# A selective scan's B spreads, its skip term and its middle split part are moved between the engines

### What is the reference?

```python
xc = silu(conv(x_in) + conv_b)
sel = einsum('ble,se->bls', xc, sel_w)
dt_in, Bm, Cm = sel[..., :R], sel[..., R:R+N], sel[..., R+N:]
dt = softplus(einsum('blr,er->ble', dt_in, dt_w) + dt_b)
dA = exp(dt[..., None] * A)
dBu = dt[..., None] * Bm[:, :, None, :] * xc[..., None]
# h = dA_t * h + dBu_t ;  y_t = sum over n of h * C_t
y = ys + D_param * xc
y = y * silu(z)
out = einsum('ble,de->bld', y, out_w)
```

### Which lines change?

TensorE's order around a GpSimd drive j: the spreads of j and of j - 1 both stand in front of the sum of that round (at k = j - 2), and the round after has a sum and no spread. D * xc becomes one more matmul in the sum, against the identity scaled by D (`skip`, made once by VectorE): for columns 0 to 511 at state 7, for the others at state 9 of each half. `Y_LATE` and the two operations L1153 and L1173 go; the multiply with silu(z) reads `y_sum`, or the banks for the second half. The late cast of the middle part goes from VectorE (behind scan 3) to ScalarE (behind decay 1).

```diff
-MIDDLE_LATE = 3
+SKIP_AT = (7, 9)
-Y_LATE = (NS + 4, NS + 6)
@@ TensorE, sum_states
+                    if n in SKIP_AT:
+                        pe.wait_ge(skip_ready, 1)
+                        c = SKIP_AT.index(n)
+                        mm(ps[:, 6 + c, :], skip[:, :], xc[:, g, c * CH:(c + 1) * CH], start=False, stop=False)
@@ TensorE, order of the stage
                 spread_b(0)
+                spread_b(1)
                 for k in range(2 * NS + LAG):
-                    if k + 1 < 2 * NS:
+                    if k + 2 in POOL_DRIVES:
+                        spread_b(k + 1)
+                        spread_b(k + 2)
+                    elif k and k + 1 < 2 * NS and k + 1 not in POOL_DRIVES:
                         spread_b(k + 1)
@@ ScalarE
                 decay(1)
+                act.wait_ge(sem["sel_read"], at(pair, "sel_read", 2))
+                act.activation(bc[D:P, 1, :], rest_of(1)[D:P], ACT.Copy).then_inc(sem["mid_late"], 1)
@@ VectorE, once
+            dve.tensor_scalar(skip[:, :], ident, v("D"), None, ALU.mult).then_inc(skip_ready, 1)
@@ VectorE, in the stage
-                    if k == MIDDLE_LATE:
-                        split_middle(1)
                     if k in LOW_LATE:
                         c = LOW_LATE.index(k)
+                        dve.wait_ge(sem["mid_late"], at(pair, "mid_late", 1))
                         split_low(1, slice(c * CH, (c + 1) * CH))
-                    if k in Y_LATE:
-                        c = Y_LATE.index(k)
-                        cols = slice(c * CH, (c + 1) * CH)
-                        dve.wait_ge(sem["y_copied"], at(pair, "y_copied", 1))
-                        dve.scalar_tensor_tensor(out=u[:, 0, cols], in0=xc[:, 0, cols], scalar=v("D"),
-                                                 in1=y_sum[:, cols], op0=ALU.mult, op1=ALU.add)\
-                           .then_inc(sem["y_read"], 1)
                     if k in Y_GATED:
-                        dve.wait_ge(sem["y_read"], at(pair, "y_read", c + 1))
-                        dve.tensor_tensor(u[:, 0, cols], u[:, 0, cols], zs[:, 0, cols], ALU.mult)\
+                        dve.wait_ge(sem["y_copied"], at(pair, "y_copied", 1))
+                        dve.tensor_tensor(u[:, 0, cols], y_sum[:, cols], zs[:, 0, cols], ALU.mult)\
@@ VectorE, end of the pair
-                    dve.scalar_tensor_tensor(out=u[:, 1, cols], in0=xc[:, 1, cols], scalar=v("D"),
-                                             in1=ps[:, 6 + c, :], op0=ALU.mult, op1=ALU.add).then_inc(sem["y_read"], 1)
-                    dve.wait_ge(sem["y_read"], at(pair, "y_read", NC + 1 + c))
-                    dve.tensor_tensor(u[:, 1, cols], u[:, 1, cols], zs[:, 1, cols], ALU.mult)\
+                    dve.tensor_tensor(u[:, 1, cols], ps[:, 6 + c, :], zs[:, 1, cols], ALU.mult)\
```

More of the change, by code:

```diff
@@ L67 @@
     xin_ps=NC, z_ps=NC, z_ready=2 * NC, xc_ready=2 * NC, sel_ps=2, dt_ps=2, sel_hi=2, sel_read=2, sel_split=1 + NC,
-    dt_read=2, dt_exp=2, dt_ln=2, dt_ready=1, dt_late=NN, u_ready=1, u_late=NN,
+    dt_read=2, dt_exp=2, dt_ln=2, dt_ready=1, dt_late=NN, mid_late=1, u_ready=1, u_late=NN,
     b_ps=2 * NS, dA_ready=2 * NS, dbu_ready=2 * NS - len(POOL_DRIVES), b_copied=len(POOL_DRIVES),
@@ L71 @@
     c_rows=2, c_stored=16 * 2, c_loaded0=16 * 11, c_loaded1=16 * 11, c_loaded2=16 * 10,
-    y_summed=2 * NS + 1, y_copied=1, y_read=2 * NC, gated_y=2 * NC,
+    y_summed=2 * NS + 1, y_copied=1, gated_y=2 * NC,
     logit_ps=1, top_diff=1, top_silu=1, gates_ready=1, gatesT_ps=1, gatesT_sb=1,
@@ L104, in build_tower @@
         padded = ctx.enter_context(nc.semaphore("padded"))
+        skip_ready = ctx.enter_context(nc.semaphore("skip_ready"))
         conv_folded = ctx.enter_context(nc.semaphore("conv_folded"))
@@ L122, in build_tower @@
         in_z = sb("in_z", [P, E])
+        skip = sb("skip", [P, E])
         in_x = sb("in_x", [P, LAGS, E])
@@ L286, in ffn_in, with rest_of @@
             return scratch[:, 2 * l + g]
+        def rest_of(g):
+            return scratch[:, 6] if g == 0 else y_sum
         SEL_BANK, DT_BANK = (0, 6), (2, 4)
@@ L1075, in _ @@
                 shrink(1)
-                def rest_of(g):
-                    return scratch[:, 6] if g == 0 else y_sum
                 def sel_rest(g):
@@ L1319 @@
 ACT_CHAIN = 16
-DVE_CHAIN = 32
+DVE_CHAIN = 31
 def kernel(**a):
```

### What did one profiled run look like?

The page is one execution under the profiler, slowest core; times in us unless marked ns, Lnnn a source line. Parts: engine busy times, 40 slices in busy tenths (PEclk is TensorE's granted clock), DMA queues, the critical chain, the costliest instruction groups (busy, mean ns, idle before and its releaser), DMA issues. The chain is left out here.

```text
span 1568.7 us, 16221 instructions
## 1 busy us (share of the span) xinstructions
PE 1318.0 (84%) x5498; PEld 559.8 (36%) x5514; DVE 1075.6 (69%) x1237; ACT 599.6 (38%) x883; POOL 468.9 (30%) x262
## 2 busy tenths in 40 slices
PE   6866699988976679998996768999999667899897
PEld 2222233346422233325632223332563222333265
DVE  2589965674558995567455898656736599865673
ACT  0444343244253434325425342532541634343344
POOL 3268800022007870002100886000300288500030
PEclk9979999997997999999898899999989789999997
DMA  8334420000013432000001343200000244220000
GB/s 246 110 109 148 146 60 10 1 1 1 14 44 117 140 132 68 1 0 1 1 14 57 120 151 104 69 1 1 1 1 14 70 133 142 91 52 0 1 2 14
DMA packets 43379, 93.63 MB, mean 60 GB/s; under 512 B 6786, under 2 KB 23970, under 8 KB 42786
## 3 DMA queue, kind: packets, MB, share of 16 engines
q1 hardware_dynamic: 42690, 88.25, 17.2%
q10 hardware_dynamic: 608, 4.34, 0.9%
HBM read 87.84 MB, written 4.73 MB: 59 GB/s over the span
## 5 line engine op out<-in xcount | busy, mean ns | idle before, releaser
L439 POOL TENSOR_TENSOR scratch<-scratch 128x1024 f32<-128x1024 f32 x124 | 302.4, 2449 | 374.3 <-DVE scratch L1126 372.7
L585 PE MATMUL ps<-scratch,consts 128*128 128x512 f32 x512 | 274.6, 666 | 28.0 <-POOL scratch L439 27.5
L453 POOL TENSOR_TENSOR work<-work,rmax 128x512 f32<-128x512 f32 x64 | 67.4, 1053 | 624.4 <-DVE rmax L1284 624.4
L899 ACT ACTIVATE ps<-steps,vec 128x1024 f32<-128x1024 f32 x128 | 142.7, 1116 | 244.8 <-DVE scratch L1126 242.2
L1126 DVE TENSOR_TENSOR_SCAN scratch<-ps,scratch 128x1024 f32<-128x1024 f32 x100 | 225.8, 2278 | 0.7
L1186 DVE TENSOR_TENSOR scratch<-scratch,ps 128x1024 f32<-128x1024 f32 x108 | 131.8, 1221 | 117.9 <-PE ps L642 112.2
L567 PE MATMUL ps<-bc,pick 128*128 128x512 bf16 x240 | 84.1, 431 | 149.1 <-DVE scratch L1115 145.0
L943 ACT ACTIVATE scratch<-ps 128x1024 f32<-128x1024 f32 x108 | 108.8, 1023 | 175.6 <-PE ps L629 175.6
L585 PEld LDWEIGHTS ps<-scratch,consts 128*128 128x128 f32 x512 | 104.8, 209 | 137.7 <-issue 81.3
L1115 DVE TENSOR_TENSOR scratch<-steps,ps 128x1024 f32<-128x1024 f32 x100 | 121.8, 1218 | 36.9 <-PE ps L567 32.3
L629 PE MATMUL ps<-h_odd,w 64*128 64x512 f32 x512 | 140.9, 636 | 3.8 <-ACT scratch L943 3.7
(11 more groups left out here) (196 smaller groups left out, 1655.4 us busy)
## 6 DMA issues: line engine op xcount, KB each, us to landing
scratch<-c_rows SPq DMA_DIRECT2D x128, 512.0 KB, 3.7
steps<-routed_table SPq DMA_DIRECT2D x128, 64.5 KB, 1.9
decayT<-in_decayT SPq DMA_DIRECT2D x8, 512.0 KB, 16.5
work<-in_table ACTq DMA_DIRECT2D x1, 2064.0 KB, 14.6
routed_table<-work SPq DMA_DIRECT2D x1, 2064.0 KB, 6.3
w<-in_w ACTq DMA_DIRECT2D x4, 512.0 KB, 21.3
out<-h_even SPq DMA_DIRECT2D x4, 512.0 KB, 2.6
bc<-in_x_next SPq DMA_DIRECT2D x3, 512.0 KB, 3.6
```

Source lines behind the costliest of these rows:

```text
L439: pool.tensor_tensor(hc_slot(k), hs_slot(k), c_slot(k), ALU.mult).then_inc(sem["hc_ready"], 1)
L585: m = mm(ps[:, 6 + c, :], ident, hc_slot(k)[:, c * CH:(c + 1) * CH], start=(n == 0), stop=(n == NS - 1))
L899: act.activation(banks(dA_bank(k)), dt[:, k // NS, :], ACT.Exp, scale=v("A", k % NS))\
```

### What were the times without the change?

| | kernel before |
|---|---|
| median of 3 runs | 1569.34 us |
| profiled execution | 1570.53 us, span 1568.7 us |
| mean granted TensorE clock | 0.937 |
| TensorE matmul busy | 1318.0 us, 84% |
| VectorE busy | 1075.6 us, 69% |
| ScalarE busy | 599.6 us, 38% |
| GpSimd busy | 468.9 us, 30% |

### Did it help?

Faster: a run takes 1.4% less time than it did.

The changed kernel took 1550.4 us (median of 4 runs, 1543.9 to 1552.0) against 1569.9 of the kernel before beside it: a ratio of 0.9864, 95% interval 0.9832 to 0.9897, 19.5 us less. 1549 with a range of 1540 to 1559 had been forecast. A second set of four runs gave 1552.1 and 0.988 (0.9866 to 0.9894). Seven of these eight runs took 1550.3 to 1553.0 us.

The account below looks back on a forecast made before the run. VectorE was taken to set the scan stage's pace, losing time to late spreads and stuck operations. Gains of 4.5 us in pairs 1 to 3 and 5.35 in pair 0 total 19, taken as 20: 1569.3 to 1549, range 1540 to 1559.

Parts of the forecast that it names:

- spread first, drive 4: At drive 4, low clock: the spread no longer waits behind a sum, drive at 480.25 instead of 481.66, gain 1.4 us.
- cast to ScalarE, meetings, drive 8: Cast leaving VectorE gains 0.7 us, drive 8's place leaves about 0.3, another meeting with a GpSimd product costs 0.3.
- drive 12: Before drive 12: L1146 stays stuck at 2.46 us and hides the spread either way, gain 0.
- drives 16 and 20: At full clock the copy chain of 3.75 us replaces the wait behind a sum: gains 0.5 and 0.3 us.
- L1153 before drive 22: This operation goes into the sum; it held drive 22 from 547.28 to 548.20, gain 0.9 us.
- L1153 before drive 24: The stuck operation goes; drive 24 comes 3.75 us after drive 23 instead of 6.02, gain 2.25.
- gate behind scan 24: The gated multiply behind scan 24 meets GpSimd's product of state 23, ending some 0.9 us later: loss 0.7 us.
- drive 28: Before drive 28: full clock expected, L1160 stuck, 6.0 us instead of 4.46 after drive 27, loss 1.55; low clock, gain 0.4.
- end of the pair: One multiply per half instead of L1173 and a multiply: gain between 0 and 1.3 us, taken as 0.7.
- Locks giving more back: Rival: VectorE's remaining two-input operations meet GpSimd products more, 10 us less gain, 1559; chance 0.20 together with swap without effect.
- The slower rival: Two sums before one spread at low clock make it 2 to 3.7 us late; 1580 at 12 places; chance 0.03.
- The swap that does nothing: Rival: the copy chain holds the drives everywhere, only removed operations count, 12.5 us gain, 1557; chance 0.20 together with locks.

Follow-up runs that it names:

- e4: The changed kernel run once more, unaltered, to see its spread: median 1552.1 us, ratio 0.9880 to the kernel before.
- e5: Changed kernel with the gate moved behind scans 21 and 25 and the quarters of dt behind scans 4, 5, 8, 9: 1545.7 us, ratio 0.9834.
- e6: Changed kernel with the D*xc matmul for the first half of the columns at state 5 instead of 7: 1552.2 us, ratio 0.9884.
- e7: Changed kernel with only the gate moved, behind scans 21 and 25: 1541.1 us, ratio 0.9805.
- e12: e7 with two matmuls of zeros added in the second sum of every round of two sums: 1560.6 us, ratio 0.9926.
- e8: e5 with TensorE's old order of spreads and sums: 1562.4 us, ratio 0.9962.
- e1: Kernel before with only the new order of the spreads: 1568.1 us, ratio 0.9973.
- e10: e5 with the low part also moved, behind scans 12 and 13 instead of 5 and 7: 1544.5 us, ratio 0.9832.
- e11: e10 with eight bf16 matmuls in TensorE's idle time before the first GpSimd drive: 1541.3 us, ratio 0.9811.
- e2: Kernel before with only D*xc put into TensorE's sum: 1569.0 us, ratio 0.9988.

### Why was the prediction right, and where it was not?

The time fell within 1.4 us of the forecast, and most of it for the reasons given. Pair 1, each step as predicted, then as measured in the profiled execution of 1543.9 us against the earlier trace rows (the other seven executions were slower, and e4 is one of them):

| step | predicted us | measured us |
|---|---|---|
| spread first, drive 4 | 1.4 | 1.34 |
| cast to ScalarE, meetings, drive 8 | 0.7 | 0.94 |
| drive 12 | 0 | 0.76 (pairs 1 to 3) |
| drives 16 and 20 | 0.5 + 0.3 | 0.67 + 0.21 |
| L1153 before drive 22 | 0.9 | 0.91 |
| L1153 before drive 24 | 2.25 | 2.23 |
| gate behind scan 24 | -0.7 | -0.52 |
| drive 28 | -1.55 or +0.4 | -0.52; in e4 -1.55 in pair 1 |
| end of the pair | 0.7 | 0.74 |
| sum | 4.5 | 6.7; in e4 5.1 |

- **The two rows wrong, drives 12 and 28, are one step**: that the new order leaves TensorE no idle stretch above some 2 us, so that its clock stays full before drive 28. It left 2.73 us before 498.13 and 2.09 before 552.66; the clock was low where the added matmul stood, the spread came late, and the operations at drives 12 and 28 got away. The reading behind it, that low clock follows such stretches, is too simple as well: the clock was full behind 3.72 us in pair 0, and in pair 1 of the kernel before behind 4.06 us (spread at 506.87, its sum 1.88). In pairs 0 and 1 of e4 the stretch before drive 28 was 1.19 us, the clock full and the gate stuck, as the prediction had it. The meeting itself, GpSimd 0.15 us ahead and VectorE held for its whole product, was read rightly: e4, e5 and e6 show it, and e7 removes it.
- **Drive 28 is a third case**, neither of the two that I priced: free, but behind a spread made late by the low-clock matmul, 4.98 us after drive 27. For low clock there the prediction had a total of 25 us, and the stages of the profiled execution gave 26. That is luck: it had a gain of 0.4 at drive 28, where 0.52 was lost, and nothing at drive 12, where 0.76 was won.
- **The sum came out right partly by offset.** The stages gave 21.7 to 26 us instead of 19, and outside them 0 to 4 us were lost again (rest 1043.7 and 1048.2 against 1044.3). The prediction had no term for the latter.
- **The range held.** Locks giving more back, 1559, did not come. The slower rival did not occur, but e12 shows its condition is near: the prediction had 4.4 us of TensorE work under 5.8 us, 1.4 to spare, and asked for low clock in more than eight places; two more matmuls a round make three drives of pair 1 wait, one of them at full clock. (Its 6.9 us for two sums is more than twice the 3.32 of the earlier trace rows; that changes nothing in its verdict.)
- **A small term**: drive 4 comes 4.63 us after drive 3, not 4.56, since the way from ScalarE's copy to TensorE took 0.14 us (472.89 to 473.03) where I had 0.06.
- **The swap that does nothing** fell by e8, and by the stages of e1 (7.6 us). The time of e1 alone looks almost so (0.9973), which is why it would have misled.
- **The signs**: of those for wrong none came. No drive j+1 waits 0.15 us or more, at most two L1157 a pair are above 2 us, the granted clock in the stage is 0.89 to 0.91 where it was 0.87 to 0.88, and scan 2 starts 1.14 us after drive 3 as before. Of those for right, drive 20 came at 3.94 instead of 3.8, and the gate at 2.76 us in all pairs came in none here and in two of e4.
- The wait for the spread was to fall to some 15 us and is 22.6: I had left out 4.8 us in drive 2, which the swap doesn't touch, and the late spread at drives 12 and 28.

Not settled: when the clock falls outside the stage. The extra low stretches behind the scan stand in some executions of a kernel and not in others, and differ between kernels (rest of 1042.6 to 1052.4 us). No run here changed only that.

### What carries over to other kernels?

Where two engines hold each other off, a difference of 0.15 us in their start can become 2 us, so the place just behind another engine's start can be worse than one a scan away: look for durations that differ at the same line, and try another place for the short operation, one piece at a time (the gate of e7 found a free one, the pieces of e5 and e10 met new products). Parts of a change whose waits hide behind one another are to be tested also with the hiding stall gone: in the stage the swap brought 7.6 us alone and 19.7 beside moved pieces. And compare the stage as well as the whole: the three parts brought 7 us of 19 by their times and all of it by their stages, since the rest of the span differed by up to 10 us. Before giving an engine more work in its idle time, measure what the cover is worth by adding work that does nothing, as e12 does.

### What did the runs show of the hardware that I had not expected?

- A VectorE operation that followed another by 0.03 us did not keep its place against GpSimd: L1157 took 2.45 us behind L1104's 0.69 in e5, with the product's record open since 485.67. The same quarter behind scan 5 took 0.40 us in e10, where the low part was elsewhere.
- The granted clock was low behind some idle stretches of TensorE and not behind others of the same length: in the scan stages of the two profiled kernels low behind 2.09, 2.5 and 2.73 us, full behind 2.09, 3.72 and 4.06. In e11 full clock was gone again behind a wait of 1.21 us in two pairs of four.
- Outside the stage that was changed, the same code took up to 10 us more or less of 1545, by low granted clock in two or three stretches. A change worth 2 to 10 us in its own stage can be nearly invisible in the whole (e2: 10.1 and 2).
